# Conditioned layer norm and gated MLP on 8 cores: small loads moved to ScalarE's queue, x and weight chunk 0 first in SyncE's queue, a dummy tanh at the start

## Chip, cores and metric

The kernel runs on all 8 cores of one Trainium2 chip, each with its own 512 of the 4096 tokens and the whole of the weights. The metric is the device time of the slowest core in microseconds; the cores exchange nothing.

## What is computed

x has shape (2, 2048, 512), cond (2, 128). The first layer normalises each token and adds a vector that depends on cond alone; the second is an RMS norm with a scale from cond and a gated MLP with 2048 hidden units, whose activations are rounded to 8 bit and whose down weights are rounded to -1, 0 and 1.

```
# first layer
out = (x - mean) * rsqrt(var + 1e-5) * weight + bias
out = out + tanh(cond @ lin_w.T + lin_b)[:, None, :]
x   = out * weight + bias
# second layer
scale = cond @ norm_w.T + 1.0
h = x * (scale[:, None, :] * rsqrt(mean(x * x) + 1e-6))
val, gate = split(h @ up_w.T, 2)
h = val * gelu(gate, approximate=False)
y = act_quant(h) @ weight_quant(down_w).T
result = y + x
```

## The kernel before

All engines run programs written out by hand, with semaphores between them; each engine works in the order in which its instructions are written, and a wait holds up everything behind it.

**Tiles.** A core's 512 tokens are 4 tiles of 128 (t = 0 to 3), each 128 x 512 numbers, 256 KB. The 2048 hidden units are 16 chunks; the up weights of a chunk (gate and value) are one transfer of 512 KB into one of six buffers of `w_raw`. The down weights follow later in 8 transfers of 512 KB. `lin_sb` (256 KB) holds the linear weights of the first layer, `norm_sb` (256 KB) those of the second; both lie in memory that `w_down` uses later. `vec_col` is a small tile of 13 numbers for each partition: weight, bias, lin_b and cond.

**Loads (L199 to L234).** SyncE issues every load: lin, vectors, x tiles 0 to 2, norm, chunk 0, x tile 3, chunks 1 to 5, and later the others when their buffers come free.

**The conditioning vector.** TensorE multiplies `lin_sb` with cond (L330) as soon as the vectors and lin are there; VectorE adds lin_b (L570, `add_lin_b`); ScalarE takes the tanh (L441), its first instruction, ahead of which a table of functions is loaded; VectorE multiplies with weight (L575, `shift_vector`) and adds the rest (L579, `add_shift`); TensorE spreads the result over all partitions (L251, second time, `spread_col`). From `norm_sb` TensorE makes the scale of the second layer (L337), behind that spread.

**The x tiles.** VectorE takes the statistics of a tile (L542, `layer_stats`, which waits for the tile's load), its mean and variance (L546), subtracts the mean and multiplies (L551, `centre`), and finishes the first layer (L558, `first_layer`, which needs the spread vector). GpSimd makes the roots (L491, L493) and the normalised tile z (L505). ScalarE sums the squares (L397). TensorE turns z (L261, `turn_z`) and ScalarE and VectorE write it in two half-precision parts (L403, L564).

The order on VectorE around the change is this; the third statistics stand ahead of `shift_vector`:

```
            layer_stats(0)
            layer_stats(1)
            add_lin_b()
            layer_stats(2)
            shift_vector()
            layer_mean(0)
            layer_mean(1)
            layer_mean(2)
            add_shift()
            centre(0)
```

**The weights.** ScalarE sums the absolute values of a chunk (L411, `sum_weights`, which waits for the chunk's load) and makes its high part (L417), VectorE its low part (L627, `w_lo`), whose end frees the buffer for another load.

**The MLP.** 22 units of matmuls (L276) run over the chunks, the first two and last four chunks once for each half of the tokens; ScalarE applies gelu (L463), VectorE multiplies (L634). Then h is scaled and rounded, and the down products follow (L315), and the output is stored. The first unit needs tiles 0 and 1 only; the others need all four.

Of the kernel before, what the change touches and what calls it, by code (L numbers as in the profile page):

```python
# [25 lines left out]
ACT = mybir.ActivationFunctionType  # L26
AX = mybir.AxisListType
F32 = mybir.dt.float32
# [4 lines left out]
P = 128  # L33
# [20 lines left out]
def mlp_kernel(nc, x, vecs, lin_wt, norm_wt, up, down, out):  # L54
# [4 lines left out]
    T = TOK // P  # L59
# [17 lines left out]
    units += [(j, half) for half in halves for j in range(J - LATE, J)]  # L77
    U = len(units)
    last_unit_of_chunk = {j: u for u, (j, _) in enumerate(units)}
    last_unit_of_half = [U - LATE - 1, U - 1]  # L80

# [6 lines left out]
    hmax_steps = [(j, count, both, last_unit_of_chunk[j + count - 1]) for j, count in ((0, 2), (2, 3), (5, 3), (8, 3))]  # L88
    hmax_steps += [(J - LATE - 1, LATE, half, last - 1) for half, last in zip(halves, last_unit_of_half)]
    hmax_beside = {last + 1: n for n, (_, _, _, last) in enumerate(hmax_steps)}  # L90
    hmax_steps_of_half = [len(hmax_steps) - 1, len(hmax_steps)]

# [10 lines left out]
    with ExitStack() as ctx:  # L103
        def sb(name, shape, dt):
            return ctx.enter_context(nc.sbuf_tensor(name, shape, dt))
# [4 lines left out]
        def sem(name):  # L110
            return ctx.enter_context(nc.semaphore(name))
# [14 lines left out]
        lin_sb, norm_sb = (w_down[:, 2 * i:2 * i + 2, :].rearrange("p j d -> p (j d)").bitcast(F32) for i in range(2))  # L126
        vec_col = sb("vec_col", [P, 3 * K + 1], F32)
# [2 lines left out]
        cond_col = sb("cond_col", [P, 6, K], F32)  # L130
        scale_col = sb("scale_col", [P, K], F32)
        zs = sb("zs", [P, 4 + K], F32)
        z_scale = zs[:, 4:]
        ones = sb("ones", [P, P], F32)
        warm_ones = sb("warm_ones", [P, 512], F16)
# [33 lines left out]
        vec_loaded, lin_loaded, norm_loaded = sem("vec_loaded"), sem("lin_loaded"), sem("norm_loaded")  # L169
# [5 lines left out]
        warm_ones_ready, vec_done, w_sq_spread = sem("warm_ones_ready"), sem("vec_done"), sem("w_sq_spread")  # L175
# [23 lines left out]
        @block.sync  # L199
        def _(sp):  # L200
            def load_x(t):
                sp.dma_start(x1[:, t, :], x_rows[t]).then_inc(x_loaded[t], 16)

            def load_up(c):
                if c >= RAW_SLOTS:
                    sp.wait_ge(w_lo_done, c - RAW_SLOTS + 1)
                sp.dma_start(w_raw[:, c % RAW_SLOTS, :], up[c]).then_inc(raw_loaded[c % RAW_SLOTS], 16)

            def load_down(i):
                sp.dma_start(down_raw[:, i * JP:(i + 1) * JP, :], down[:, i * JP:(i + 1) * JP, :]  # L210
                             ).then_inc(down_loaded[i], 16)

            sp.dma_start(lin_sb, lin_wt).then_inc(lin_loaded, 16)
            sp.dma_start(vec_col[:, :], vecs).then_inc(vec_loaded, 16)
            for t in range(T - 1):
                load_x(t)
            sp.dma_start(norm_sb, norm_wt).then_inc(norm_loaded, 16)
            load_up(0)
            load_x(T - 1)
            for c in range(1, RAW_SLOTS):  # L220
                load_up(c)
            for u in range(3, J - 4):
                for c in sum_beside.get(u + 1, []):
                    load_up(c)
                sp.wait_ge(h_done, u)
                for i in down_sum_beside.get(u + 1, []):
                    load_down(i)
            for n, (t, cols) in enumerate(outputs[:-1]):
                if n < TH:
                    sp.wait_ge(early_out_ready, n + 1)  # L230
                else:
                    sp.wait_ge(out_ready, n - TH + 1)
                sp.dma_start(out_rows[t][:, cols], x1[:, t, cols]).then_inc(out_stored, 16)
            sp.wait_ge(out_stored, 16 * len(outputs))  # L234
# [159 lines left out]
        def _(act):  # L394
# [39 lines left out]
            def scale_y(t):  # L434
# [2 lines left out]
                act.wait_ge(deq_ready, 1)  # L437
                nc.scalar.activation(z[:, t, :], y_ps[t][:, :], ACT.Copy, scale=tok_deq[:, t:t + 1]).then_inc(y_scaled, 1)  # L438

            act.wait_ge(shift_step, 1)  # L440
            nc.scalar.activation(cond_col[:, 3, :], cond_col[:, 2, :], ACT.Tanh).then_inc(tanh_done, 1)  # L441
            sum_weights(0)
# [34 lines left out]
            t, cols = outputs[-1]  # L477
# [331 lines left out]
def build_program(shapes):  # L809
    nc = bass.Bass("TRN2", target_bir_lowering=False)  # L810
    args = [nc.dram_tensor(name, shape, F32, kind="ExternalInput").ap() for name, shape in shapes.items()]
    out = nc.dram_tensor("out", shapes["x"], F32, kind="ExternalOutput").ap()
    mlp_kernel(nc, *args, out)
    return nc
# [31 lines left out]
```

## Time and profile before

| | us |
|---|---|
| median of 3 runs | 130.91 |
| lowest and highest | 130.45 and 132.7 |
| the profiled execution, as timed | 130.96 |
| its span on the slowest core (7) | 129.3 |
| spans of the other cores | 127.4 to 129.1 |
| TensorE busy on core 7 | 113.4 (88%) |
| VectorE busy | 95.4 (74%) |
| ScalarE busy | 70.0 (54%) |
| GpSimd busy | 34.1 (26%) |

The span runs from the first to the last instruction of a core in the profile; the time as run also has what lies around it. Times inside the profile count from the start of the span. SPq and ACTq are the queues of SyncE and ScalarE; a DMA issue shown there is the time of issuing, not of the transfer. The part in square brackets at the end of a row is the idle time of the engine ahead of the instruction, and what ended it.

### The profile page before, as it was taken

To read this page: it belongs to the slowest core of one execution; us is meant where nothing else is said; L and a number is where in the kernel's file an instruction comes from. 1 tells how busy PE (TensorE), PEld (TensorE's weight loads), DVE (VectorE), ACT (ScalarE), POOL (GpSimd) and SP (SyncE) were. 2 spreads that over 40 slices of the span, in tenths; PEclk is the share of its full clock that TensorE was granted. 3 is DMA by queue.
4 is the path that set the end of the run, shared out by engine and by line. 5 is a ranking of instruction groups with operands and counts; after the bars stand their busy time and mean duration, and the time that the engine had idled before them with its cause. 6 is when DMAs were issued, how large, how long until landed. Compare 5 with 4: busy or idle time off the path is not lost.

```text
span 129.3 us, 2370 instructions; the slowest of 8 cores (127.4 to 129.3 us)
## 1 busy us (share of the span) xinstructions
PE 113.4 (88%) x687; PEld 70.6 (55%) x687; DVE 95.4 (74%) x174; ACT 70.0 (54%) x119; POOL 34.1 (26%) x46
## 2 busy tenths in 40 slices
PE   0342999699999999999999999999997899999990
PEld 0332755498744454444544445448886698644560
DVE  1036996845784146673848999999999888999991
ACT  0007697777747789798585965253212015533910
POOL 2002688700000000000003714624699300000340
PEclk9999999999999999999999999999999999999998
DMA  3799994100689999988353200000000000000035
GB/s 74 134 302 316 313 310 127 51 8 0 172 191 265 288 295 316 291 293 198 132 162 92 77 3 0 0 0 5 0 0 0 0 5 3 0 0 0 0 134 195
DMA packets 5196, 15.36 MB, mean 119 GB/s; under 512 B 704, under 2 KB 960, under 8 KB 5184
## 3 DMA queue, kind: packets, MB, share of 16 engines
q1 hardware_dynamic: 5040, 15.08, 39.4%
q8 instruction: 6, 0.10, 0.3%
q10 hardware_dynamic: 144, 0.13, 0.3%
q14 instruction: 6, 0.05, 0.1%
HBM read 14.16 MB, written 1.05 MB: 118 GB/s over the span
## 4 chain that ended last, share of the span: by engine, by line
PE 69%; POOL 7%; DVE 6%; issue 5%; DMA 5%; ACT 3%; SPq 1%; DVEq 0%; POOLq 0%; ACTq 0%
PE val_ps L276 30%; PE gate_ps L276 29%; DMA x<-x 5%; PE turn_ps L315 4%; POOL z L505 3%; PE val_ps L315 2%; POOL rms L493 2%; POOL radicand L491 2%; DVE hmax_part L646 2%; PE wsum_ps L245 1%; DVE h L690 1%; DVE hmax L648 1%; ACT L441 1%; ACT h L430 1%; PE val_ps L251 1%
## 5 line engine op out<-in xcount | busy, mean ns | idle before, releaser
L276 PE MATMUL gate_ps<-zT,w_up 128*128 128x256 f16 (+1 forms) x264 | 46.0, 321 | 0.4
L276 PE MATMUL val_ps<-zT,w_up 128*128 128x256 f16 (+1 forms) x264 | 45.4, 321 | 0.0
L276 PEld LDWEIGHTS gate_ps<-zT,w_up 128*128 128x128 f16 x264 | 25.7, 98 | 17.4 <-issue 1.6
L276 PEld LDWEIGHTS val_ps<-zT,w_up 128*128 128x128 f16 x264 | 25.8, 98 | 14.4
L463 ACT ACTIVATE gelu<-gate_ps,w_deq 128x256 f32<-128x256 f32 (+1 forms) x22 | 12.5, 570 | 32.5 <-PE gate_ps L276 29.8
L627 DVE SCALAR_TENSOR_TENSOR w_up<-w_raw,wscale,w_up 128x1024 f16<-128x1024 f32 x16 | 21.3, 1334 | 6.1 <-ACT w_up L417 6.0
L529 POOL TENSOR_SCALAR down_raw<-down_raw,dmean 128x1024 f32<-128x1024 f32 x8 | 11.3, 1414 | 44.2 <-DVE dmean L655 44.2
L634 DVE SCALAR_TENSOR_TENSOR h<-val_ps,w_deq,gelu 128x256 f32<-128x256 f32 (+1 forms) x22 | 13.2, 600 | 8.0 <-PE val_ps L276 8.0
L417 ACT ACTIVATE w_up<-w_raw,wscale 128x1024 f16<-128x1024 f32 x16 | 18.1, 1137 | 0.9 <-DVE wscale L611 0.9
L411 ACT ACTIVATE w_up<-w_raw 128x1024 f16<-128x1024 f32 x16 | 16.7, 1047 | 0.7 <-DMA w_raw<-up 0.7
L523 POOL TENSOR_SCALAR w_down<-down_raw 128x1024 f16<-128x1024 f32 x8 | 8.7, 1095 | 13.2 <-DVE down_raw L661 13.2
L646 DVE TENSOR_REDUCE hmax_part<-h 128x512 f32<-128x1536 f32 (+1 forms) x5 | 9.7, 1930 | 0.2 <-DVE h L634 0.2
L423 ACT ACTIVATE w_down<-down_raw 128x1024 f16<-128x1024 f32 x8 | 8.3, 1043 | 0.0
L536 POOL TENSOR_TENSOR x<-z,x 128x512 f32<-128x512 f32 x2 | 2.5, 1270 | 19.3 <-ACT z L438 19.3
L315 PE MATMUL turn_ps<-w_down,q 128*128 128x512 f16 x32 | 7.4, 379 | 0.0
L441 ACT ACT_TABLE_LOAD x1 | 1.3, 1283 | 10.0 <-DVE cond_col L570 10.0
L315 PE MATMUL val_ps<-w_down,q 128*128 128x512 f16 (+1 forms) x32 | 6.5, 325 | 0.1
L430 ACT ACTIVATE h<-h 128x512 f32<-128x512 f32 x6 | 3.8, 625 | 5.3 <-DVE h L690 5.3
L330 PE MATMUL small_ps<-vec_col,w_down 128*128 128x1 f32 x8 | 1.8, 351 | 5.2 <-DVE cond_col L716 5.2
L661 DVE TENSOR_SCALAR down_raw<-down_raw 128x1024 f32<-128x1024 f32 x8 | 6.3, 792 | 0.0
L251 PE MATMUL val_ps<-ident,cond_col 128*128 128x128 f32 x8 | 2.2, 428 | 4.3 <-DVE cond_col L579 4.3
L690 DVE TENSOR_TENSOR h<-h,small_ps 128x512 f32<-128x512 f32 x8 | 5.3, 677 | 0.1
(90 smaller groups left out, 113.9 us busy)
## 6 DMA issues: line engine op xcount, KB each, us to landing
w_raw<-up SPq DMA_DIRECT2D x16, 512.0 KB, 7.6
down_raw<-down SPq DMA_DIRECT2D x8, 512.0 KB, 6.4
x<-x SPq DMA_DIRECT2D x4, 256.0 KB, 6.5
out<-x SPq DMA_DIRECT2D x3, 256.0 KB, 2.3
w_down<-lin_wt SPq DMA_DIRECT2D x1, 256.0 KB, 3.4
w_down<-norm_wt SPq DMA_DIRECT2D x1, 256.0 KB, 7.1
out<-x SPq DMA_DIRECT2D x1, 128.0 KB, 2.4
out<-x ACTq DMA_DIRECT2D x1, 128.0 KB, 2.1
```

The source lines that it names most:

```text
L276: mm = nc.tensor.matmul(bank[:, toks], w_up[:, j % UP_SLOTS, w_part, g, k, :], zT[:, z_part, k, toks], start=(n == 0 and k == 0), stop=(n ...
L315: mm = nc.tensor.matmul(y_ps[n][:, cols], q[:, j, t * P:(t + 1) * P], w_down[:, j, cols], start=(j == 0), stop=(j == J - 1))
L411: nc.scalar.activation(w_up[:, c % UP_SLOTS, 0].rearrange("p g k f -> p (g k f)"), w_raw[:, c % RAW_SLOTS, :], ACT.Abs, scale=2.0 / W_TOP, ...
L417: nc.scalar.activation(w_up[:, c % UP_SLOTS, 0].rearrange("p g k f -> p (g k f)"), w_raw[:, c % RAW_SLOTS, :], ACT.Copy, scale=wscale[:, c ...
L423: nc.scalar.activation(w_down[:, 2 * i:2 * i + 2, :], down_raw[:, 2 * i:2 * i + 2, :], ACT.Abs, accum_out=dsum[:, i:i + 1]).then_inc(dsum_ ...
L463: nc.scalar.activation(gelu[:, u % 2, toks], gate_ps[u % 2][:, toks], ACT.Gelu, scale=w_deq[:, j:j + 1]).then_inc(gelu_done, 1)
L523: nc.gpsimd.tensor_scalar(w_down[:, 2 * i:2 * i + 2, :], down_raw[:, 2 * i:2 * i + 2, :], 1.0, -ROUND, ALU.mult, ALU.add).then_inc(down_re ...
L529: nc.gpsimd.tensor_scalar(piece, piece, dmean[:, 2:3], ROUND, ALU.mult, ALU.add).then_inc(down_rounded, 1)
L627: nc.vector.scalar_tensor_tensor(lo, w_raw[:, c % RAW_SLOTS, :], wscale[:, c:c + 1], hi, ALU.mult, ALU.subtract).then_inc(w_lo_done, 1)
L634: nc.vector.scalar_tensor_tensor(h[:, j, toks], val_ps[u % 2][:, toks], w_deq[:, j:j + 1], gelu[:, u % 2, toks], ALU.mult, ALU.mult).then_ ...
L646: nc.vector.tensor_reduce(hmax_part[:, toks], run, AX.X, ALU.max, apply_absolute_value=True).then_inc(hmax_part_done, 1)
L690: nc.vector.tensor_tensor(group, group, qs_ps[hf][:, 0:HALF].rearrange("p (o t) -> p o t", o=1).to_broadcast([P, QG, HALF]), ALU.mult).the ...
```

## The change

Three things are done. The vectors, lin and norm are issued by ScalarE instead of SyncE, ahead of everything else there, in the order vectors, lin, norm. SyncE issues x tiles 0 and 1, then chunk 0, then x tiles 2 and 3, then the other chunks. ScalarE runs a tanh of one column of ones into a tile of its own that nothing reads, after the three issues and after `warm_ones` is set, and so loads its table there. The order on VectorE, TensorE and GpSimd is as before.

```diff
+        table_col = sb("table_col", [P, 1], F32)
...
-            sp.dma_start(lin_sb, lin_wt).then_inc(lin_loaded, 16)
-            sp.dma_start(vec_col[:, :], vecs).then_inc(vec_loaded, 16)
-            for t in range(T - 1):
-                load_x(t)
-            sp.dma_start(norm_sb, norm_wt).then_inc(norm_loaded, 16)
+            load_x(0)
+            load_x(1)
             load_up(0)
-            load_x(T - 1)
+            load_x(2)
+            load_x(3)
             for c in range(1, RAW_SLOTS):
                 load_up(c)
...
+            act.dma_start(vec_col[:, :], vecs).then_inc(vec_loaded, 16)
+            act.dma_start(lin_sb, lin_wt).then_inc(lin_loaded, 16)
+            act.dma_start(norm_sb, norm_wt).then_inc(norm_loaded, 16)
+            act.wait_ge(warm_ones_ready, 1)
+            nc.scalar.activation(table_col[:, :], warm_ones[:, 0:1], ACT.Tanh)
             act.wait_ge(shift_step, 1)
             nc.scalar.activation(cond_col[:, 3, :], cond_col[:, 2, :], ACT.Tanh).then_inc(tanh_done, 1)
```

SyncE's queue at the start of the program, before (`w_down<-lin_wt` and `w_down<-norm_wt` are the loads of lin and norm, `w_raw<-up` are weight chunks, `x<-x` tiles of x):

```order
L213 DMA w_down<-lin_wt 128x512
L214 DMA vec_col<-vecs 128x13
L202 DMA x<-x 128x512 x3
L217 DMA w_down<-norm_wt 128x512
L207 DMA w_raw<-up 128x1024
L202 DMA x<-x 128x512
L207 DMA w_raw<-up 128x1024 x6
```

The same place after:

```order
L203 DMA x<-x 128x512 x2
L208 DMA w_raw<-up 128x1024
L203 DMA x<-x 128x512 x2
L208 DMA w_raw<-up 128x1024 x6
L211 DMA down_raw<-down 128x1024
```

The third x tile stood ahead of chunk 0 and now stands behind it; three transfers have left the queue.

ScalarE at the start of the program, before (`cond_col<-cond_col` is the tanh of the conditioning vector):

```order
L441 ACTIVATE cond_col<-cond_col 128x4
L411 ACTIVATE w_up,wsum<-w_raw 128x1024
L397 ACTIVATE z,ssq<-x 128x512 x2
L446 ACTIVATE scale_col<-small_ps 128x4
L411 ACTIVATE w_up,wsum<-w_raw 128x1024
```

The same place after:

```order
L439 DMA vec_col<-vecs 128x13
L440 DMA w_down<-lin_wt 128x512
L441 DMA w_down<-norm_wt 128x512
L443 ACTIVATE table_col<-warm_ones 128x1
L445 ACTIVATE cond_col<-cond_col 128x4
L410 ACTIVATE w_up,wsum<-w_raw 128x1024
L396 ACTIVATE z,ssq<-x 128x512 x2
L450 ACTIVATE scale_col<-small_ps 128x4
```

Three issues and the dummy tanh stand ahead of the tanh; the rest is as it was.

## Rows read from the trace of the kernel before

**Rows 1.** Spans of the cores and mean granted clock.

```profile
core 0: 128.1 us, clock 0.998
...
core 4: 128.1 us, clock 1.000
...
core 7: 129.3 us, clock 0.996
```

**Rows 2.** Chain that ended last, core 7: start us, us, what.

```profile
2.90 6.32 DMA x<-x
...
9.74 0.15 DVE cond_col L570
9.96 1.28 ACT L441
11.26 0.21 ACT cond_col L441
...
15.20 0.20 POOL radicand L491
...
23.88 1.78 POOL z L505
25.66 0.24 issue
25.90 0.63 PE turn_ps L261 x4
```

**Rows 3.** Timeline of core 7, 0 to 14 us: start us, us, engine, line.

```profile
1.96 1.36 SPq L202 DMA_DIRECT2D x<-x  x3
3.37 0.43 SPq L217 DMA_DIRECT2D w_down<-norm_wt  x1
3.84 0.43 SPq L207 DMA_DIRECT2D w_raw<-up  x1
...
9.13 0.69 DVE L542 BATCH_NORM_STATS2 stats<-x 128x6 f32<-128x512 f32 x1 [1.45 <-DMA x<-x]
...
9.80 0.68 DVE L542 BATCH_NORM_STATS2 stats<-x 128x6 f32<-128x512 f32 x1
...
11.56 0.16 DVE L575 TENSOR_TENSOR cond_col<-cond_col,vec_col 128x4 f32<-128x4 f32 x1 [1.08 <-ACT cond_col L441]
...
12.13 1.06 ACT L411 ACTIVATE w_up<-w_raw 128x1024 f16<-128x1024 f32 x1 [0.67 <-DMA w_raw<-up]
```

**Rows 4.** Timelines of core 0 (first three rows) and core 4 (last three).

```profile
10.39 0.16 DVE L575 TENSOR_TENSOR cond_col<-cond_col,vec_col 128x4 f32<-128x4 f32 x1 [0.92 <-ACT cond_col L441]
...
11.33 1.06 ACT L411 ACTIVATE w_up<-w_raw 128x1024 f16<-128x1024 f32 x1 [1.04 <-DMA w_raw<-up]
...
24.73 0.63 PE L261 MATMUL turn_ps<-ident,z 128*128 128x128 f32 x4 [1.20 <-POOL z L505]
...
10.45 0.16 DVE L575 TENSOR_TENSOR cond_col<-cond_col,vec_col 128x4 f32<-128x4 f32 x1 [0.30 <-ACT cond_col L441]
...
12.71 1.06 ACT L411 ACTIVATE w_up<-w_raw 128x1024 f16<-128x1024 f32 x1 [2.37 <-DMA w_raw<-up]
...
25.34 0.63 PE L261 MATMUL turn_ps<-ident,z 128*128 128x128 f32 x4 [1.11 <-POOL z L505]
```

**Rows 5.** Windows of core 7: engines' busy time, granted clock, DMA share, GB/s.

```profile
2.00:4.00 2.00, 0.00 (x0) 0.00 (x0) 0.00 (x0) 0.00 (x0) 0.00 (x0) 1.00 0.94 207
4.00:6.00 2.00, 0.78 (x4) 0.81 (x4) 0.24 (x2) 0.00 (x0) 0.00 (x0) 1.00 0.64 86
6.00:8.00 2.00, 2.00 (x9) 1.61 (x9) 0.69 (x1) 0.00 (x0) 0.00 (x0) 1.00 0.91 254
8.00:10.00 2.00, 0.02 (x1) 0.00 (x0) 0.87 (x3) 0.04 (x1) 0.00 (x0) 1.00 1.01 330
```

**Rows 6.** Timeline of core 7: first use of lin.

```profile
5.22 1.84 PE L330 MATMUL small_ps<-vec_col,w_down 128*128 128x1 f32 x8 [5.22 <-DVE cond_col L716]
```

**Rows 7.** Timeline of core 7: the one DMA that ScalarE issued.

```profile
126.89 0.37 ACTq L479 DMA_DIRECT2D out<-x  x1
```

## The prediction

> **What bounds the kernel now.** I read the spans of the cores first, then the chain of work that ended last, then the first 15 us in order of time, on the slowest core and on two others. The spans differ by core: 128.1 us on cores 0 and 4, 129.3 us on core 7 [rows 1]. The chain of core 7 [rows 2] falls into two parts that a reader should keep apart. From 25.90 us on, when TensorE turns the fourth tile of z, it is almost nothing but matmuls; this part is the same wherever the start has come to: 129.3 - 25.90 = 103.4 us on core 7, 128.1 - 24.73 = 103.4 on core 0, 128.1 - 25.34 = 102.8 on core 4 [rows 1, 2, 4]. So a microsecond won or lost ahead of that point is won or lost in the span.
>
> Ahead of it the chain reads: second tile of x lands, its statistics, lin_b added at 9.74, ScalarE's table load at 9.96 (1.28 us), tanh at 11.26, and shift_vector on VectorE (L575) at 11.56 [rows 2, 3]. From L575 to the fourth turn it takes 25.90 - 11.56 = 14.34 us on core 7 and 24.73 - 10.39 = 14.34 on core 0; on core 4, where the first weight chunk came at 12.71, it takes 14.89 [rows 2 to 4]. That stretch is GpSimd's series of roots and normalisations, 15.20 to 25.66 [rows 2]. The change touches none of it. Hence one formula for each core: span = start of L575 + 14.34 + 103.4 (102.8 on core 4), and everything is in when L575 starts.
>
> **The table load.** Before, lin_b is added at 9.74, the load starts 0.22 us later, and tanh 1.30 us after the load [rows 2]. After, the load stands behind three DMA issues on ScalarE's queue. One issue there took 0.37 us [rows 7] and on SyncE the steps from issue to issue are (3.37 - 1.96)/3 = 0.47 us [rows 3], so the three are over near 1.1 + 3 x 0.47 = 2.5 us, the load near 3.8, the dummy tanh near 4.1, long ahead of the real one. ScalarE had nothing else there. So 1.30 us go from the path from lin_b to tanh. What is late next decides whether any of it is kept.
> The Trainium skill prices this otherwise ("ScalarE: Activation LUTs", section "What ACT_TABLE_LOAD costs"): a load of 1283 ns and a drain of 1380 ns, 2.66 us in all, which would double this term. The trace has the same 1.28 us for the load, but tanh starts 1.30 us after the load started, with no second part in between [rows 2], so the removed term stays 1.30.
>
> **The order of the transfers.** VectorE works in written order: statistics of tiles 0 and 1, add lin_b, statistics of tile 2, and only then shift_vector, which takes the tanh. Before, tile 2 was the third of the x loads, issued in one series from 1.96 us, and on core 7 its statistics ran at 9.80 without a wait, under the table load [rows 3]. After, tile 2 is issued behind chunk 0, 512 KB. Bytes up to and with a transfer, both queues counted: before, chunk 0 was complete with lin, x0, x1, x2 and norm (5 x 256 KB) + 512 KB = 1,792 KB; after, tile 2 is complete with x0, x1, chunk 0 and itself, 1,280 KB on SyncE's queue, plus 512 KB that ScalarE's queue has issued before about 2.5 us, which is the same 1,792 KB. Where these bytes had landed is seen in the first L411, whose wait a DMA ended: 12.13 us on core 7, 12.71 on core 4, 11.33 on core 0 [rows 3, 4]. L575 follows the start of a statistics instruction by no less than 0.61 us (lin_b at 9.74 after the start at 9.13 [rows 2, 3]). So with an unchanged flow of data L575 starts at 12.13 + 0.61 = 12.74 on core 7 (11.56 before) and at 12.71 + 0.61 = 13.32 on core 4 (10.45 before) [rows 3, 4]. The whole saving on the table is then spent waiting for tile 2: the instruction that was free under the table load becomes what the others wait for.
>
> **How much better the flow of data gets.** The same bytes move, but the tiny vectors (13 numbers for each partition) no longer stand between lin and x in one queue, and two queues feed the engines. Core 7 moved 207 GB/s in 2 to 4 us, 86 in 4 to 6, 254 in 6 to 8 and 330 in 8 to 10 [rows 5]. Lower bound of the gain g: nothing, since 4 to 6 us is 64% busy with the same vectors, which must still be moved by the same engines. Upper bound: 4 to 6 us filled at the rate of 8 to 10, (330 - 86) x 2 / 330 = 1.5 us. An unfilled first stretch adds (330 - 207) x 2 / 330 = 0.7, and I use that only for the far end. I take g = 0.5, a third of the upper bound, as the share of busy time of 0.64 there leaves about a third of the stretch empty.
> The Trainium skill speaks against the change here ("DMA: Bandwidth & Descriptors", section "Issuing engines are not separate DMA queues"): DMAs issued by the scalar, sync or gpsimd engine end on the same 16 DMA engines and interleave, and only issue time is saved. By that rule g would be near 0 and the time 0.5 us above my forecast. The trace has only one queue in the first 16 us, so no row tests it yet; the rates of rows 5 leave room for both.
>
> **Smaller edits, taken at nothing.** lin and vectors from ScalarE: before, their first user on TensorE started at 5.22 [rows 6], and they were needed only for lin_b at 9.74. Even 2 us later they are hidden under the wait for tile 2; if that cover went, tanh would follow them one for one. norm: used behind the spread of the shift, and it is issued ahead of tile 2, so it lands ahead of it. Chunk 0 lands earlier, which takes away core 4's extra 0.55 us (14.89 against 14.34) but nothing on core 7. Tile 3 lands behind the same bytes as before. SyncE's three issues fewer are off the path: chunk loads later wait for VectorE's w_lo, not for issue time.
>
> **The sum.** Core 7: 12.13 - 0.5 + 0.61 = 12.24, against 11.56: +0.7; span 12.24 + 14.34 + 103.4 = 130.0. Core 4: 12.71 - 0.5 + 0.61 = 12.82, span 12.82 + 14.34 + 102.8 = 130.0. The slowest core comes to 130.0 us, 0.7 more than 129.3. The profiled execution took 130.96 us by the clock of the runs, 1.66 more than its span, and agrees with the median of 130.91. 130.0 + 1.66 = 131.7 us.
>
> **Rivals.**
> (A, forecast) Tile 2 behind chunk 0 is the new wait, as above: 131.7; with g from 0 to 1, 131.2 to 132.2.
> (B, not slower) Two queues fill the hole of 4 to 6 us entirely. Place: the landing of tile 2; it decides from g = 1.2, where core 7 has L575 at 12.13 - 1.2 + 0.61 = 11.54, as before. At g = 1.5 the span is 11.24 + 14.34 + 103.4 = 129.0, time 130.6; with the first stretch filled too, g = 2.2, 129.9. For it: the hole stands exactly where the tiny vectors pass. Against it: 2 to 4 us is slow as well, with large rows only.
> (C, slower than A) The queues share packet by packet so that the tiny vectors hold up both, and x comes later than by the count of bytes: tile 2 lands where one more 256 KB would have, 256 KB at 254 to 330 GB/s, so 0.8 to 1.0 us more, and g = 0: 132.2 + 1.0 = 133.2. It would pass 2% (133.5) only with g below -1.3. For it: all cores have a poor rate from 4 to 6; against it: the bytes are the same.
> (D, the table is the whole story) Tile 2 does not matter, because VectorE finds it landed when tanh is done. Then L575 follows lin_b by 0.22 + 0.30 us instead of 1.82: -1.3 us, 129.7. Against it: 1,792 KB would have to land by about 9.8 us, while on core 7 chunk 0, with those bytes, came at 12.13 [rows 3].
>
> **How the numbers follow.** Chances: A 0.60, B 0.22, C 0.13, D 0.05. The predicted time is A's. The range leaves out D's and B's far end and the far end of C: 130.3 to 133.0. A measurement of this kernel can tell about 2% from no change, 2.6 us: 128.3 to 133.5. Faster than that needs L575 before 9.0 us, a small part of D: 0.03. Slower needs the third statistics to start later than 11.56 + 2.6 - 0.61 = 13.55 us: part of C, 0.05. Within: 0.92.
>
> **What the changed profile would show.** Right: one table load near 2.5 us; tanh near 9 us or before; the third statistics on VectorE with a wait that DMA x ended, starting near 11.6 on the slowest cores, and L575's successor line 0.6 us behind it; 14.3 us from there to the fourth turn; 103.4 behind it. Wrong: if the third statistics have no wait or start before 11 us, g is larger (B, D); if they start after 12.7, C; if the 14.34 grows, something that I took at nothing (norm, chunk 1, tile 3) has come onto the path; if tanh is later than the third statistics, lin has been held up in ScalarE's queue.

## The result, and the profile after

The changed kernel takes 131.59 us (median of 9 runs, 131.37 to 132.47), the kernel before 130.71 beside it; the ratio is 1.0091, 95% interval 1.006 to 1.0122. The forecast was 131.7, which is 0.7 us above the kernel before; measured were 0.9. The profiled execution of the changed kernel took 131.5 us, and its slowest core is core 5 with a span of 129.9.

The start of core 5 in order of time, and the turn of its fourth tile (start, duration, engine and line, what; in brackets the idle time ahead and what ended it):

```profile
2.53 1.28 ACT L443 ACT_TABLE_LOAD   x1 [2.53 <-DVE warm_ones L715]
...
7.39 0.69 DVE L546 BATCH_NORM_STATS2 stats<-x 128x6 f32<-128x512 f32 x1 [1.59 <-DMA x<-x]
...
8.02 1.84 PE L329 MATMUL small_ps<-vec_col,w_down 128*128 128x1 f32 x8 [8.02 <-DMA w_down<-lin_wt]
...
9.96 0.16 DVE L574 TENSOR_TENSOR cond_col<-small_ps,vec_col 128x4 f32<-128x4 f32 x1 [1.87 <-PE small_ps L329]
10.22 0.20 ACT L445 ACTIVATE cond_col<-cond_col 128x4 f32<-128x4 f32 x1 [6.19 <-DVE cond_col L574]
12.21 1.06 ACT L410 ACTIVATE w_up<-w_raw 128x1024 f16<-128x1024 f32 x1 [1.79 <-DMA w_raw<-up]
13.04 0.69 DVE L546 BATCH_NORM_STATS2 stats<-x 128x6 f32<-128x512 f32 x1 [2.91 <-DMA x<-x]
...
13.64 0.14 DVE L579 TENSOR_TENSOR cond_col<-cond_col,vec_col 128x4 f32<-128x4 f32 x1
...
27.54 0.63 PE L260 MATMUL turn_ps<-ident,z 128*128 128x128 f32 x4 [1.19 <-POOL z L509]
```

The table is loaded at 2.53 (the dummy tanh follows 1.29 us behind the start of the load, at 3.82, so here too the load has no second part), and the real tanh runs at 10.22 with no load ahead of it, 0.26 us after lin_b. Then comes the new wait: VectorE stood idle for 2.91 us at the third statistics until tile 2 had landed, and shift_vector (L579 here, L575 before) follows 0.60 us behind their start, at 13.64. Before, it came at 11.56 on the slowest core and at 10.39 and 10.45 on cores 0 and 4 [rows 3, 4]. All 8 cores of the changed kernel have this wait, of 1.74 to 3.16 us, ended by a DMA of x. A second thing moved that the prediction had taken at nothing as long as the wait for tile 2 covers it: lin lands later, TensorE's first matmuls start at 8.02 on core 5 (5.22 on core 7 before [rows 6]), and lin_b now waits for them; the wait for tile 2 hides it. Run 2 takes that cover away.

The DMA issues of core 5 tell why (each row: transfer, queue, size, us from issue to landing). The first two were issued at about 1.5 us, the last two at 1.97 and 1.99:

```profile
x<-x SPq DMA_DIRECT2D x1, 256.0 KB, 5.8
w_down<-lin_wt ACTq DMA_DIRECT2D x1, 256.0 KB, 6.4
...
w_raw<-up SPq DMA_DIRECT2D x1, 512.0 KB, 10.2
w_down<-norm_wt ACTq DMA_DIRECT2D x1, 256.0 KB, 10.5
```

Transfers that stand at the same place of the two queues land almost together, even norm and chunk 0, of which one has half the bytes: on all 8 cores here and all 8 of run 5, norm lands 0.1 to 0.6 us behind chunk 0. So the two queues seem to take turns by pieces, not by bytes (both transfers have 128 rows; norm's are half as long). Run 7 is a harder test of this. By the Trainium skill ("DMA: Bandwidth & Descriptors", section "Queues, rings and completion order") each DMA engine goes round the queues packet by packet; these landings agree with turns of that kind.

### The profile page after: what moved, and what is told of

Its sections match the earlier page's. It is cut to its first block, busy times and chain, and to the rows that moved or that the text cites. A ratio compares the mean times of both kernels' runs of the same rounds, so it can differ in the third digit from the quotient of the medians.

```text
span 129.9 us, 2372 instructions; the slowest of 8 cores (128.3 to 129.9 us)
## 1 busy us (share of the span) xinstructions
PE 113.2 (87%) x687; PEld 70.5 (54%) x687; DVE 94.2 (73%) x174; ACT 70.1 (54%) x120; POOL 33.9 (26%) x46
## 4 chain that ended last, share of the span: by engine, by line
PE 69%; DMA 8%; POOL 6%; issue 6%; DVE 5%; ACT 2%; SPq 1%; DVEq 0%; POOLq 0%; ACTq 0%
PE val_ps L275 30%; PE gate_ps L275 29%; DMA x<-x 8%; PE turn_ps L314 4%; POOL z L509 3%; PE val_ps L314 2%; POOL rms L497 2%; DVE hmax_part L650 2%; PE wsum_ps L244 1%; DVE h L694 1%; ACT h L429 1%; DVE hmax L652 1%; PE val_ps L250 1%; POOL radicand L495 1%; PE wsum_ps L314 1%
## 5 line engine op out<-in xcount | busy, mean ns | idle before, releaser
L467 ACT ACTIVATE gelu<-gate_ps,w_deq 128x256 f32<-128x256 f32 (+1 forms) x22 | 12.6, 571 | 31.9 <-PE gate_ps L275 28.6
L546 DVE BATCH_NORM_STATS2 stats<-x 128x6 f32<-128x512 f32 x4 | 2.8, 692 | 4.7 <-DMA x<-x 4.5
L329 PEld LDWEIGHTS small_ps<-vec_col,w_down 128*128 128x128 f32 x8 | 1.8, 327 | 8.0 <-issue 8.0
## 6 DMA issues: line engine op xcount, KB each, us to landing
w_down<-norm_wt ACTq DMA_DIRECT2D x1, 256.0 KB, 10.5
```

Source lines behind the costliest of these rows:

```text
L467: nc.scalar.activation(gelu[:, u % 2, toks], gate_ps[u % 2][:, toks], ACT.Gelu, scale=w_deq[:, j:j + 1]).then_inc(gelu_done, 1)
```

## The experiments

All ratios are to the kernel before, run in the same series; in brackets stands the 95% interval. Runs 1 to 4 are one series, 5 to 8 the second, on another chip, and 9 to 12 the third, on the chip of the first. The kernel before took 129.46, 130.1 and 130.16 us in them, and 130.71 beside the changed kernel in the result above, so ratios are compared across series with care; landings on single cores come from one profiled execution each. "Turn" is the turn of the fourth tile of z (before: L261), from which on the path is the same.

**1. The dummy tanh alone.**

```diff
+        table_col = sb("table_col", [P, 1], F32)
...
+            act.wait_ge(warm_ones_ready, 1)
+            nc.scalar.activation(table_col[:, :], warm_ones[:, 0:1], ACT.Tanh)
             act.wait_ge(shift_step, 1)
```

> The kernel before, with the dummy tanh alone; every load stays in SyncE's queue in the old order. Theory (the wait for tile 2 behind chunk 0 eats the saving): here tile 2 is still the third x load and has landed near 9.2 to 9.8, so the saving is kept. On core 7 of the trace of before, lin_b is added at 9.74, tanh follows at 9.96, and shift_vector comes at 9.80 + 0.61 = 10.4 instead of 11.56. Expected: shift_vector 1.0 to 1.3 us earlier on the slowest core, time 129.8, ratio to before 0.991 (0.985 to 0.997). Rival (the two queues, not the order, are what costs; the table load is hidden anyway): ratio 1.00.

Measured: 129.24 us, ratio 0.9972 (0.9938 to 1.0006), short of the expected 0.991 and not to be told from no gain. shift_vector comes at 8.9 to 10.0 us on all cores, as expected, but the time hardly follows. Core 1 of this run, the slowest, shows why:

```profile
8.92 0.15 DVE L578 TENSOR_TENSOR cond_col<-cond_col,vec_col 128x4 f32<-128x4 f32 x1
...
13.15 1.06 ACT L412 ACTIVATE w_up<-w_raw 128x1024 f16<-128x1024 f32 x1 [4.84 <-DMA w_raw<-up]
...
25.78 0.63 PE L262 MATMUL turn_ps<-ident,z 128*128 128x128 f32 x4 [1.11 <-POOL z L508]
```

The turn is 16.86 us behind shift_vector, not 14.34. ScalarE works in order, and its sum over chunk 0 (L412) stands ahead of the squares of tile 0: it waited 4.84 us for the chunk. From this sum to the turn it is 25.78 - 13.15 = 12.63 us, and the same on the other cores with a late chunk (12.61 to 12.62 on cores 0, 4, 5 and 7), and on core 4 of the kernel before: 25.34 - 12.71 = 12.63 [rows 4]. So the start has two limits: turn = the later of shift_vector + 13.9 to 14.34 and chunk 0's sum + 12.6. The kernel before has both nearly level (11.56 + 14.34 = 25.90 against 12.13 + 12.6 = 24.7 on core 7 [rows 3]); take one away and the other binds.

**2. Tile 2 ahead of chunk 0 again.**

```diff
-            load_up(0)
             load_x(2)
+            load_up(0)
             load_x(3)
```

> The changed kernel, with x tile 2 put back ahead of chunk 0 in SyncE's queue; lin, vectors and norm stay in ScalarE's queue, the dummy tanh stays. Theory: tile 2 lands by 10 us instead of 12.9; shift_vector follows tanh or the third statistics at 10.4 to 10.8 instead of 13.5; time 129.3 to 130.2, ratio to before 0.988 to 0.995, which is 0.979 to 0.986 of the changed kernel. Rival (ScalarE's queue is at fault: lin now lands at 7.5 to 8.0 and the x tiles share their turns with norm): shift_vector stays at 11.5 or later, ratio to before 1.00 or more.

Measured: 129.82 us, ratio 1.0013 (0.9987 to 1.0039): by the time alone this met the rival's 1.00, by the trace it refutes it. shift_vector is back at 9.4 to 10.6 us, so it was the place of tile 2 that held it, and not ScalarE's queue. That queue has a smaller price of its own: lin_b waits for the matmuls with the late lin on all 8 cores, and shift_vector starts at 10.05 on the mean of the cores, against 9.49 in run 1. And chunk 0 now comes last, as core 4, the slowest, shows:

```profile
10.31 0.15 DVE L579 TENSOR_TENSOR cond_col<-cond_col,vec_col 128x4 f32<-128x4 f32 x1
...
13.38 1.06 ACT L410 ACTIVATE w_up<-w_raw 128x1024 f16<-128x1024 f32 x1 [3.32 <-DMA w_raw<-up]
...
26.00 0.63 PE L260 MATMUL turn_ps<-ident,z 128*128 128x128 f32 x4 [1.19 <-POOL z L509]
```

26.00 - 13.38 = 12.62 again. The mechanism of the forecast holds; the gain expected of this run was missed for the second limit.

**3. The third statistics behind the first layer.** Statistics and mean of tile 2 behind `first_layer(1)` on VectorE, its root behind `normalise(1)` on GpSimd, loads as in the changed kernel.

```diff
             add_lin_b()
-            layer_stats(2)
             shift_vector()
             layer_mean(0)
             layer_mean(1)
-            layer_mean(2)
...
             first_layer(1)
+            layer_stats(2)
+            layer_mean(2)
             layer_stats(3)
```

> The changed kernel with all its loads, but VectorE takes the statistics and mean of tile 2 behind first_layer(1), and GpSimd its root behind normalise(1); the loads stay in the changed order, so tile 2 still lands near 12.9. Theory: only the order of waits on VectorE turned the late tile into a loss. shift_vector comes right after tanh, at about 10.5 on the slowest core instead of 13.5; chunk 0 at 12.1 then holds up the squares of tile 0 a little, so the fourth turn comes 1.5 to 2.5 us earlier than in the changed kernel; ratio to before 0.985 to 1.000. Rival (the landing of tile 2 itself bounds the start, wherever it is waited for): as the changed kernel, 1.009.

Measured: 130.47 us, ratio 1.0073 (1.0054 to 1.0092). That is outside the theory's 0.985 to 1.000 and near the rival's 1.009, but the rival's 1.009 stood for the changed kernel, and in this series that is nearer 1.017: run 4, the changed kernel less its dummy tanh, had 1.0167 (1.0139 to 1.0194). So the new order wins 0.9%. shift_vector follows tanh at once, at 9.35 to 10.61, and on seven of eight cores the third statistics have no wait for tile 2 where they stand now, which rules the rival out; on the slowest core the turn comes at 26.43, against 27.72 in run 4. But on core 2, where chunk 0 was early (its sum starts at 10.37), the turn comes at 26.16, which is 15.64 behind shift_vector at 10.52 instead of 14.0. Cores 3 to 6 show the same (15.64 to 15.66): the moved work has a price of 1.6 us in its new place. Half a confirmation: the wait was the order's fault, and this order has a cost of its own that the expectation left out.

**4. The changed kernel without the dummy tanh.**

```diff
-        table_col = sb("table_col", [P, 1], F32)
...
-            act.wait_ge(warm_ones_ready, 1)
-            nc.scalar.activation(table_col[:, :], warm_ones[:, 0:1], ACT.Tanh)
```

> The changed kernel without the dummy tanh, so the table is loaded behind lin_b as before. Theory: the load (1.3 us) stands wholly under the wait for tile 2: tanh ends near 10.0 + 0.2 + 1.3 + 0.2 = 11.7, tile 2's statistics end near 13.6; time as the changed kernel, ratio to before 1.009 (1.006 to 1.012). Rival (the dummy tanh saves 1.3 us here and the loads cost 2.2): ratio to before 1.019.

Measured: 131.82 us, ratio 1.0167 (1.0139 to 1.0194). By the numbers written down this met the rival's 1.019 rather than the theory's 1.009.

**5. The changed kernel again** is there to decide that:

> The changed kernel itself, run beside the others of this call, since the kernel before took 129.46 us in the first call of experiments against 130.71 in its runs beside the changed kernel. If the chip makes no difference to the ratio: 1.009 (1.006 to 1.012), and then the kernel without the dummy tanh (1.017 in the call before) was slower than it by 0.8%. If the chip makes the difference: 1.014 to 1.019, and the dummy tanh is worth nothing here.

Measured: 132.28 us, ratio 1.0173 (1.013 to 1.0216). With and without the dummy tanh the changed kernel is the same, as far as two series on two chips with intervals of 0.3 to 0.4% each way can tell. The trace of run 4 says it more sharply; its slowest core, 6:

```profile
9.75 1.28 ACT L442 ACT_TABLE_LOAD   x1 [9.75 <-DVE cond_col L571]
11.04 0.20 ACT L442 ACTIVATE cond_col<-cond_col 128x4 f32<-128x4 f32 x1
...
13.11 0.69 DVE L543 BATCH_NORM_STATS2 stats<-x 128x6 f32<-128x512 f32 x1 [3.45 <-DMA x<-x]
...
13.72 0.15 DVE L576 TENSOR_TENSOR cond_col<-cond_col,vec_col 128x4 f32<-128x4 f32 x1
```

The load is back on the path to tanh and costs nothing, as the statistics of tile 2 start 2.07 us after tanh; on all 8 cores shift_vector follows the start of those statistics by 0.61 or 0.62 us. One of the three parts of the change is thus worth nothing in the company of another.

**6. norm behind tile 3 in SyncE's queue.**

```diff
             load_x(3)
+            sp.dma_start(norm_sb, norm_wt).then_inc(norm_loaded, 16)
...
-            act.dma_start(norm_sb, norm_wt).then_inc(norm_loaded, 16)
```

> The changed kernel with norm issued by SyncE behind x tile 3 instead of by ScalarE. Theory (the bytes ahead of tile 2 set its landing, whichever queue they come from): 256 KB less ahead of it at 254 to 330 GB/s, so tile 2 and shift_vector 0.8 to 1.0 us earlier, chunk 0 as well; 0.6 to 0.8% faster than the changed kernel beside it. Rival (a transfer on ScalarE's queue takes only turns that SyncE's queue leaves free): as the changed kernel.

Measured: 131.55 us, ratio 1.0108 (1.0065 to 1.0151) against 1.0173 for the changed kernel beside it. The intervals overlap, but the size is the expected 0.6%, and in the traces the third statistics start at 9.2 to 12.6 us against 10.6 to 13.0, on the mean of the cores at 10.90 against 11.73: 0.83 us earlier, where 0.8 to 1.0 was expected and the rival had nothing. It fits the count of bytes ahead of tile 2; one execution of each does not prove it.

**7. The vectors last in ScalarE's queue.**

```diff
-            act.dma_start(vec_col[:, :], vecs).then_inc(vec_loaded, 16)
             act.dma_start(lin_sb, lin_wt).then_inc(lin_loaded, 16)
             act.dma_start(norm_sb, norm_wt).then_inc(norm_loaded, 16)
+            act.dma_start(vec_col[:, :], vecs).then_inc(vec_loaded, 16)
```

> The changed kernel with the vectors issued last by ScalarE, behind lin and norm. It looks at the stretch near 4.6 to 5.6 us in which hardly anything is moved in both traces (before: 53 and 119 GB/s in 4 to 5 and 5 to 6 us on core 7; changed: 86 and 51). If the 128 rows of 52 bytes cause the hole, it goes to where they land now, and 4 to 6 us moves over 200 GB/s. If it is something of the start of the program, it stays at 4.6 to 5.6. The time is longer in either case, by 0 to 2 us, as VectorE waits for the vectors before its first statistics.

Measured: 132.89 us in one run; the first statistics come behind the wait for the vectors, at 12.19 on core 7. Rates, as the mean over the 8 cores of the half microseconds from 4.0 to 6.0: 141, 66, 123 and 121 GB/s before; 246, 193, 182 and 201 in the changed kernel of this series; 341, 260, 195 and 131 here. In these single executions the first microsecond of the stretch is faster without the tiny rows, and a dip at 5 to 6 us stays. Its cause is open.

The landings of this run say more. The vectors, 6.5 KB in 128 rows, now stand third in ScalarE's queue, at the place of chunk 0, 512 KB in 128 rows, in SyncE's. From issue to landing they took 8.6 to 9.6 us and chunk 0 8.4 to 9.5, on each core within 0.2 us of each other. So the turns of the two queues go by rows or groups of them and not by bytes. And tile 2 landed 9.2 us after its issue on the mean of the cores, as in run 5 (9.7 in the first profile of the changed kernel): nothing in these executions says that the vectors hold it up.

**8. The dummy tanh, with norm behind chunk 0.** All loads in SyncE's queue, as in run 1, with two lines exchanged.

```diff
-            sp.dma_start(norm_sb, norm_wt).then_inc(norm_loaded, 16)
             load_up(0)
+            sp.dma_start(norm_sb, norm_wt).then_inc(norm_loaded, 16)
```

> The kernel before with the dummy tanh, and norm behind chunk 0 in SyncE's queue (lin, vectors, x0, x1, x2, chunk 0, norm, x3). In the run with the dummy tanh alone, shift_vector came 1 us or more earlier, but the fourth turn followed the first weight sum by 12.6 us on the cores where chunk 0 came late. Theory (two limits: turn = the later of shift_vector + 14.0 to 14.3 and chunk 0 + 12.6): chunk 0 lands 0.8 us earlier, so ratio 0.990 to 0.996 to before, and 0.3 to 0.6% faster than the dummy tanh alone. Rival (norm, landing near 12.5 now, holds up the scale of the second layer): ratio 1.00 or more.

Measured: 129.24 us against 130.1, ratio 0.9944 (0.992 to 0.9969): 0.6% under the kernel before. Against run 1 (0.9972, to 0.9938 at the lower end) the intervals overlap. On core 0:

```profile
9.79 0.14 DVE L578 TENSOR_TENSOR cond_col<-cond_col,vec_col 128x4 f32<-128x4 f32 x1
10.77 1.06 ACT L412 ACTIVATE w_up<-w_raw 128x1024 f16<-128x1024 f32 x1 [1.35 <-DMA w_raw<-up]
...
23.90 0.63 PE L262 MATMUL turn_ps<-ident,z 128*128 128x128 f32 x4 [0.79 <-POOL z L508]
```

Chunk 0's sum starts at 10.70 on the mean of the cores, 1.2 us earlier than in run 1, and the turn is at 23.4 to 24.4, against 25.2 to 27.6 in the changed kernel of the same series. The rival was not empty, though: on four cores TensorE now waits 0.50 to 0.64 us for norm ahead of the scale of the second layer. On two of them, 3 and 7, the turn comes 14.6 us behind shift_vector and 13.3 behind chunk 0's sum, later than either limit, and 12.3 us behind the first use of norm. Sent later, norm is a third limit.

**9. The same order without the dummy tanh** (run 8 less these lines).

```diff
-        table_col = sb("table_col", [P, 1], F32)
...
-            act.wait_ge(warm_ones_ready, 1)
-            nc.scalar.activation(table_col[:, :], warm_ones[:, 0:1], ACT.Tanh)
```

> The kernel before with norm behind chunk 0, without the dummy tanh. In the changed kernel the table load was hidden (1.0167 without the dummy tanh, 1.0173 with it). Theory: here no load of x covers it, so tanh ends 1.3 us later and shift_vector comes 0.9 to 1.3 us later than in the same order with the dummy tanh; ratio 1.001 to 1.004 to before, against 0.9944 with it. Rival (the table never mattered, moving norm gave the whole 0.6%): ratio 0.994 as with it.

Measured: 130.13 us, ratio 0.9996 (0.998 to 1.0012), just under the expected 1.001, against 0.9944 with the dummy tanh. shift_vector is 0.68 us later on the mean of the cores (10.31 against 9.63). Here, with no late load over it, the table load is worth some 0.5%, and moving norm alone gains nothing. Runs 4, 5, 8 and 9 together: the same two instructions gain nothing where tile 2 comes late, and about 0.7 us where neither tile 2 nor chunk 0 does. Run 1 lies between, as chunk 0 took its gain. Both pairs are across two series; their intervals overlap in the first and are apart in the second, and the traces carry the reading.

**10. The kernel before, profiled again.**

> The kernel before itself, for its profile beside the experiments. By the two limits, on each core: fourth turn = the later of shift_vector + 14.0 to 14.4 and the first weight sum of chunk 0 + 12.6, and the stall of TensorE ahead of the turn of hmax is 1.3 us on most cores, 0.65 on a core that chunk 0 bounds. Ratio 1.00. If the stall is 0.65 on most cores here, it is a matter of the single execution and not of the kernel.

Measured: 129.9 us. The two limits hold on all 8 cores (core 0: sum of chunk 0 at 12.14, turn at 24.76, 12.62 apart). TensorE's stall ahead of the turn of hmax (L286; hmax is the running maximum of h, from which its rounding is scaled) is 0.61 to 0.65 us on all 8 cores here, and was 1.28 to 1.32 on seven of eight in the first profile of the same kernel. So this difference belongs to the execution and not to the kernel.

**11. The maximum ahead of the clip**, alone, and **12.** with run 8. The clip is VectorE's bounding of a piece of the down weights (L661 below):

```diff
-                if u in clip_beside:
-                    clip_down(clip_beside[u])
                 if u in hmax_beside:
                     grow_hmax(hmax_beside[u])
+                if u in clip_beside:
+                    clip_down(clip_beside[u])
```

Expected of 11:

> The kernel before with the maximum ahead of the clip, and nothing else. Theory: the start of the program and this stall are two separate places on the path, so that gains add: 1.05 us of 1.3 us go, ratio 0.992 (0.988 to 0.996). Rival (VectorE's whole load bounds it, not the order): 0.998 or more.

Expected of 12:

> The kernel before with the dummy tanh, norm behind chunk 0, and, later in the program, VectorE's running maximum ahead of the clip of a down piece where both stand beside the same unit. The last run but this (dummy tanh, norm behind chunk 0) gave 0.9944 to before, with TensorE waiting 1.3 us for hmax ahead of its turn. One clip of 1.05 us stands between h and the maximum there. Theory: the stall shrinks by 1.05 us: ratio 0.986 (0.982 to 0.990). Rival (the late clip holds up the down weights, or the wait comes back at the next step): ratio 0.993 or more.

Measured: 130.38 us, ratio 1.0016 (0.9991 to 1.004) alone, and 129.84 us, ratio 0.9976 (0.9958 to 0.9995) with run 8: nothing won, and no better than run 8. The theory fell, and the rival (the wait comes back at the next step) holds. Core 7 of run 11:

```profile
98.31 0.68 DVE L661 TENSOR_SCALAR down_raw<-down_raw 128x1024 f32<-128x1024 f32 x1
98.53 0.41 PE L286 MATMUL turn_ps<-ident,hmax 128*128 128x128 f32 x2
98.91 0.47 DVE L634 SCALAR_TENSOR_TENSOR h<-val_ps,w_deq,gelu 128x256 f32<-128x256 f32 x1
...
99.53 0.41 PE L290 MATMUL turn_ps<-ident,h 128*128 128x128 f32 x2 [0.59 <-DVE h L634]
```

The turn of hmax has no wait any more, but the next turn waits for the last h, and the clip now stands ahead of that: the wait came back one instruction later.

## Why the prediction was right, and where its terms were off

**The mechanism was right.** Tile 2 behind chunk 0 became the new wait, on all cores; the table saving was spent under it (runs 4 and 5), with tile 2 back in place shift_vector returned to 9.4 to 10.6 us (run 2), and with the wait moved behind other work 0.9% came back (run 3). **That the time was met to 0.1 us was luck:** three terms of the sum were off, by +1.26, -0.34 and -1.0 us on core 7, and nearly cancelled.

**The gain g was mis-sized.** The forecast took g = 0.5, so shift_vector at 12.24 on core 7 and 12.82 on core 4. Measured were 13.50 on core 7, 13.39 on core 4 and 13.64 on core 5. The third statistics started at 11.03 to 13.04, mean 12.26, where the first sum over chunk 0 had started at 11.33 to 12.71, mean 11.89: g = -0.4 on the mean of the cores. In the pair of runs 5 and 10 it was +0.2 (mean 11.73 against 11.92). So the count of bytes by itself (g = 0) was the better estimate, and no gain from two queues can be seen. The slowest core was at 13.0 to 13.1 in three executions (the changed kernel twice, run 4), while others had tile 2 at 10.6 to 11.4; the time goes by the slowest, and the forecast had moved all cores alike. By the prediction's own sign, third statistics after 12.7, this was rival C's landing and not A's 11.6. C's price did not come, and nor did its cause: in run 7, with the vectors out of the way, tile 2 landed no earlier than in run 5. What spreads the landing over the cores is open.

**The two constants hid that error.** Core 7, before against after: shift_vector 11.56 to 13.50, +1.94; from there to the turn 14.34 to 14.00, whose cause is open (the changed kernel has 13.9 to 14.0 with and without the dummy tanh); behind the turn 103.4 to 129.9 - 27.50 = 102.4; the sum is +0.6 in the span. Of the 1.0 us behind the turn, 0.67 is the stall for hmax and 0.3 the last store (from the start of the last output on VectorE to the end of the span 2.97 us before, 2.66 after). The stall goes with one small instruction of VectorE. Core 7 before:

```profile
76.96 1.04 POOL L523 TENSOR_SCALAR w_down<-down_raw 128x1024 f16<-128x1024 f32 x1 [3.36 <-DVE down_raw L661]
76.99 1.04 DVE L613 TENSOR_SCALAR wpow<-wmax 128x2 int32<-128x2 int32 x1
...
100.83 0.41 PE L286 MATMUL turn_ps<-ident,hmax 128*128 128x128 f32 x2 [1.29 <-DVE hmax L648]
```

and core 7 after:

```profile
78.58 1.07 POOL L527 TENSOR_SCALAR w_down<-down_raw 128x1024 f16<-128x1024 f32 x1 [3.38 <-DVE down_raw L665]
78.59 0.16 DVE L617 TENSOR_SCALAR wpow<-wmax 128x2 int32<-128x2 int32 x1
...
101.75 0.41 PE L285 MATMUL turn_ps<-ident,hmax 128*128 128x128 f32 x2 [0.62 <-DVE hmax L652]
```

Beside an instruction of GpSimd that started 0.03 us ahead of it, the same work on 2 numbers for each partition took 1.04 instead of 0.16 us (0.01 us ahead in the other case), and TensorE's stall for hmax was 0.67 us longer. In the 14 profiles of this case the two always go together: five have the long instruction and the turn of hmax some 0.7 us later on seven of eight cores (before, runs 6, 8, 9 and 12), nine have them on none. A start 0.02 us behind GpSimd's went either way, so what decides it is not shown. The kernel before shows both cases (run 10), so the constant of 103.4 was one execution's; rows 4 had a hint of it, 102.8 on core 4. Its two profiles differ there by 0.65 us, 0.5%, which may be the better part of why the changed kernel was at 1.0091 in one comparison and at 1.0173 in another; single profiles do not settle that.

**What was wrongly taken as harmless.** Chunk 0 earlier was priced at nothing on core 7. It is the second limit of the start, 1.2 us under the first on core 7 before, and runs 1 and 2 ran into it. The forecast for the change did not need it, as tile 2 was later still; every attempt to keep the gain did. norm was not free either: sent later it let tile 2 and chunk 0 land 0.8 and 1.2 us earlier (runs 6 and 8), but the gain in time is within the intervals in run 6, nothing in run 9, and in run 8 norm itself came late on four cores.

**Rivals.** B and D are out: no core had tile 2 without a wait. C's landing was reached on the slowest core, but the time stayed at A's, and run 7 speaks against its cause. The rule of the Trainium skill ("DMA: Bandwidth & Descriptors", section "Issuing engines are not separate DMA queues") that DMAs of all issuing engines interleave on the same 16 DMA engines was borne out by the landings of pairs and by a g near 0; the time that it gave, 0.5 us above the forecast, was 132.2, and measured were 131.59 in the first comparison.

## What to carry to other kernels

When a stall is removed, list every wait that lies within a microsecond or two of it on each engine in order; where two limits are nearly level, lifting one gives nothing, as here shift_vector and the first weight sum. For a load, count the bytes issued ahead of it on all queues, and ask which instructions stand in order behind the wait for it; a load that is needed late (norm) can go behind the large one that is needed early, as far as its own user leaves room. A forecast of the slowest of eight cores needs the spread of a landing and not only its mean, and a constant taken from one profile should be looked at on all its cores.

## What the runs showed of the hardware

Two queues took turns by rows or groups of them, not by bytes: with three transfers of 128 rows on each, 256 KB on one landed with 512 KB on the other (10.5 and 10.2 us from issue), and 6.5 KB with 512 KB (8.6 and 8.5 us on core 0 of run 7). Early in the program the cores of the kernel before moved far less than later: 66 to 141 GB/s on the mean in 4 to 6 us, against 338 to 369 at 11.5 to 12.5; with the vectors last it was 341 GB/s at 4.0 to 4.5, falling to 131 at 5.5 to 6.0. A small instruction of VectorE took 0.16 or 1.04 us with one of GpSimd started 0.00 to 0.03 us ahead of it. The first ACTIVATE came 1.29 to 1.30 us behind the start of its table load.
